# Attention: the softmax shares are turned in 32x32 blocks by VectorE and moved between partitions by SBUF transfers

### What does this kernel compute?

```python
# b = 32 batches of 32 queries; 257 keys; 32 heads of 32 values, 8 key/value heads, each shared by 4 heads
x = x + xattn(layernorm(x), ctx_4096)          # the part that the change touches
x = x + attn(layernorm(x), eta)                # eta = 0 in the data, computed all the same
x = x + top2_of_8_experts(layernorm(x), gate_w, expert_w)

def xattn(query, ctx):
    q, k, v = query @ Wq, ctx @ Wk, ctx @ Wv   # heads split; k and v repeated 4 times
    probs = softmax(q @ k.T * head_dim ** -0.5)
    return (probs @ v) @ Wo
```

### What does the change do?

For all batches but the last two, VectorE turns the normalized shares in 32x32 blocks into a buffer in which the rows of a partition are still in the wrong group of 32 partitions, and sixteen transfers from SBUF to SBUF, 64 KB each, put each block of rows at its keys' partitions. The layout of the turned shares is (head in group, key head, key half, query). The product with the values of those batches stands at step 5 instead of step 2, and one context turn and the subtraction for the values move from step 6 to step 7 of VectorE's list. The last two batches are turned by TensorE as before. Two output-weight tiles lie elsewhere, and four output-weight loads wait for the last context tile too.

```diff
+def values_step(a):
+    return 5 if a < B - 2 else 2
...
-        pT = sh.at("pT", extra + 16 * KB, [P, NG // 2, 4 * P])
+        pT = sh.at("pT", extra + 16 * KB, [P, REP, NG, 2, SQ])
+        blocks = [sh.at("blocks0", extra + 24 * KB, [P, REP, NG, 2, SQ]), sh.at("blocks1", LOW0, [P, REP, NG, 2, SQ])]
...
+        MOVED = B - 2
...
         def copy_turned(eng, copy, a, pair):
-            if a >= 1:
-                eng.wait_ge(pv_done, a)
-            eng.wait_ge(turned, PAIRS * a + pair + 1)
-            copy(pT[:, pair, :], turn_ps).then_inc(turn_copied, 1)
+            eng.wait_ge(pv_done, a)
+            eng.wait_ge(turned, PAIRS * (a - MOVED) + pair + 1)
+            copy(pT[:, :, 2 * pair:2 * pair + 2, :, :].rearrange("p r i c q -> p i c r q"),
+                 turn_ps.rearrange("p (i c r q) -> p i c r q", i=2, c=2, q=SQ)).then_inc(turn_copied, 1)
...
+            def move_blocks(a):
+                sp.wait_ge(blocks_ready, 2 * a + 2)
+                if a >= 1:
+                    sp.wait_ge(pv_done, a)
+                for t in range(4):
+                    for r in range(REP):
+                        sp.dma_start(pT[t * 32:(t + 1) * 32, r, :, :, :].rearrange("p h c q -> p (h c q)"),
+                                     blocks[a % 2][r * 32:(r + 1) * 32, t, :, :, :].rearrange("p h c q -> p (h c q)")).then_inc(blocks_moved[a % 2], 16)
...
                 if b == B - 1:
                     sp.wait_ge(v_done, B - 1)
+                    sp.wait_ge(cT_l_ready, 4 * B)
                     for c in range(EARLY_WO, KC - 1):
                         load_wo(c)
                 load_v_last(b)
                 load_context(b)
+                if 2 <= b:
+                    move_blocks(b - 2)
...
-                    if heads and s in (4, 6):
+                    if heads and s in (4, 6) and b - 1 >= MOVED:
                         copy_turned(act, act.copy, b - 1, s // 2 - 2)
...
+            def turn_blocks(a, j):
+                if a >= 2:
+                    dve.wait_ge(blocks_moved[a % 2], 16 * 4 * REP * (a // 2))
+                dve.wait_ge(prob_ready, 2 * a + j + 1)
+                for c in range(2):
+                    o = dve.transpose(blocks[a % 2][:, :, 4 * j:4 * j + 4, c, :].rearrange("p t h q -> p h t q"),
+                                      prob[:, 4 * j:4 * j + 4, c * P:(c + 1) * P].rearrange("p h (t i) -> p h t i", i=32))
+                o.then_inc(blocks_ready, 1)
...
-                    if s == 6 and b + 2 < B:
-                        turn_context(b + 2, 0)
-                    if rest and s < 2:
+                    if rest and s < 2 and b - 2 >= MOVED:
                         copy_turned(dve, dve.tensor_copy, b - 2, s + 2)
                     if heads and s in (2, 6):
                         normalize(b - 1, s // 4)
-                    if s == 6 and project:
+                    if heads and b - 1 < MOVED and s in (3, 6):
+                        turn_blocks(b - 1, s // 4)
+                    if s == 7 and b + 2 < B:
+                        turn_context(b + 2, 0)
+                    if s == 7 and project:
...
             def times_values(a):
-                pe.wait_ge(turn_copied, PAIRS * (a + 1))
+                if a < MOVED:
+                    pe.wait_ge(blocks_moved[a % 2], 16 * 4 * REP * (a // 2 + 1))
+                else:
+                    pe.wait_ge(turn_copied, PAIRS * (a - MOVED + 1))
...
-                    if s == 2 and rest:
+                    if rest and s == values_step(b - 2):
                         times_values(b - 2)
-                    if rest and s < 2:
+                    if rest and s < 2 and b - 2 >= MOVED:
                         turn_prob(b - 2, s + 2)
-                    if heads and s in (4, 6):
+                    if heads and s in (4, 6) and b - 1 >= MOVED:
                         turn_prob(b - 1, s // 2 - 2)
```

More of the change, by code:

```diff
@@ L209, in attend @@
         kT = sb("kT", [P, 2, 2, SKP], F32)
-        wo_from = [LOW1 + 8 * D * (c + 1) + 4 * D for c in range(EARLY_WO)] + [LOW0, LOW0 + 4 * D, LOW0 + half, LOW0 + half + 4 * D, LOW1 + 4 * D]
+        wo_from = [LOW1 + 8 * D * (c + 1) + 4 * D for c in range(EARLY_WO)] + [extra + 41 * KB, extra + 45 * KB, LOW0 + half, LOW0 + half + 4 * D, LOW1 + 4 * D]
         wo_raw = [sh.at(f"wo_raw{c}", at, [P, D]) for c, at in enumerate(wo_from)]
@@ L249, in attend @@
         turned, turn_copied = sem("turned"), sem("turn_copied")
+        blocks_ready, blocks_moved = sem("blocks_ready"), [sem("blocks_moved0"), sem("blocks_moved1")]
         rsum_ready, prob_ready, pv_done, o_copied = sem("rsum_ready"), sem("prob_ready"), sh.pv_done, sh.o_copied
@@ L456, in _ @@
                         act.activation(kT[:, par, :, 0:2 * P], k_ps[:, :].rearrange("p (j n) -> p j n", j=2), ACT.Copy).then_inc(kT_ready, 1)
-                    if s == 3 and rest:
+                    if rest and s == values_step(b - 2) + 1:
                         act.wait_ge(pv_done, b - 1)
@@ L471, in _ @@
                     if (b, s) == (B + 1, 0):
+                        act.wait_ge(blocks_moved[1], 16 * 4 * REP * (MOVED // 2))
                         act.wait_ge(s_done, 2 * (B - 1))
@@ L693, in turn_prob @@
                 pe.wait_ge(prob_ready, 2 * a + pair // 2 + 1)
-                if a > 0 or pair > 0:
-                    pe.wait_ge(turn_copied, PAIRS * a + pair)
+                if a > MOVED or pair > 0:
+                    pe.wait_ge(turn_copied, PAIRS * (a - MOVED) + pair)
                 for i in range(2):
@@ L711, in times_values @@
                             i = 4 * j + g
-                            o = pe.matmul(o_ps[g * DH:(g + 1) * DH, j * P:(j + 1) * P], v_sb[:, a % 2, c, slot_cols(i)], pT[:, i // 2, (i % 2 * 2 + c) * P:(i % 2 * 2 + c + 1) * P],
+                            o = pe.matmul(o_ps[g * DH:(g + 1) * DH, j * P:(j + 1) * P], v_sb[:, a % 2, c, slot_cols(i)], pT[:, :, i, c, :],
                                           start=(j == 0 and c == 0), stop=(j == 1 and c == 1), skip_group_check=True)
```

### Where does the old version spend its time?

How to read it: one execution, slowest core, us unless ns; L and a number is a source line. 1 busy time by engine, 2 the same in 40 slices (tenths; PEclk the granted TensorE clock), 3 DMA queues, 4 the chain that set the end, 5 groups by cost and what they waited for, 6 DMA issues and landing times.

```text
span 1021.2 us, 22518 instructions
## 1 busy us (share of the span) xinstructions
PE 999.8 (98%) x8259; PEld 882.6 (86%) x8260; DVE 551.8 (54%) x962; ACT 450.4 (44%) x1064; POOL 309.4 (30%) x344
## 2 busy tenths in 40 slices
PE   8999999999999999999999999899998999999996
PEld 8999999999999999999999997677776788888885
DVE  7431165565565655555565566587888144444321
ACT  4321245554455554455554455332324354544421
POOL 2001333333333333333333320244453322222222
PEclk9999999999999999999999999899999999999999
DMA  9303424233242433424235211464448778687232
GB/s 309 108 2 85 97 49 94 62 80 86 56 94 48 94 70 72 92 50 94 56 87 161 63 67 64 122 177 91 118 144 212 243 244 239 196 265 233 51 74 40
DMA packets 70940, 117.05 MB, mean 115 GB/s; under 512 B 13312, under 2 KB 52416, under 8 KB 70848
## 3 DMA queue, kind: packets, MB, share of 16 engines
q1 hardware_dynamic: 63648, 98.96, 35.3%
q0 software_dynamic: 7200, 16.83, 7.8%
HBM read 102.00 MB, written 19.00 MB: 118 GB/s over the span
## 4 chain that ended last, share of the span: by engine, by line
PE 94%; DMA 2%; DVE 1%; issue 1%; POOL 1%; ACT 0%; SPq 0%; POOLq 0%; DVEq 0%; ACTq 0%
PE psum L643 19%; PE psum L1661 19%; PE psum L634 19%; PE psum L606 9%; PE psum L1499 8%; PE psum L698 6%; PE psum L687 4%; PE psum L712 3%; PE psum L1567 2%; PE psum L1576 2%; PE psum L671 1%; PE psum L1533 1%; DMA out_x<-x 1%; DMA xg<-n_scratch,idx 1%; PE psum L1511 1%
## 5 line engine op out<-in xcount | busy, mean ns | idle before, releaser
L347 POOL TENSOR_TENSOR cT_l<-cTr,cT_h 128x512 fp32r<-128x512 f32 x128 | 165.1, 1291 | 342.3 <-ACT cT_h L399 342.3
L450 ACT ACTIVATE psum<-psum,nmax 128x257 f32<-128x257 f32 x256 | 115.0, 449 | 94.5 <-DVE nmax L565 94.5
L634 PE MATMUL psum<-cT_h,wkv_h 128*128 128x256 f32 x512 | 155.1, 303 | 0.0
L643 PE MATMUL psum<-wkv_h,cT_h 128*128 128x256 f32 x512 | 153.6, 300 | 0.0
L643 PE MATMUL psum<-wkv_h,cT_l 128*128 128x256 f32 x512 | 145.0, 283 | 0.0
L643 PE MATMUL psum<-wkv_l,cT_h 128*128 128x256 f32 x512 | 145.0, 283 | 0.0
L634 PE MATMUL psum<-cT_h,wkv_l 128*128 128x256 f32 x512 | 144.9, 283 | 0.0
L634 PE MATMUL psum<-cT_l,wkv_h 128*128 128x256 f32 x512 | 144.7, 283 | 0.0
L565 DVE TENSOR_REDUCE nmax<-psum 128x4 f32<-128x1028 f32 x64 | 78.6, 1228 | 119.7 <-PE psum L687 119.7
L643 PEld LDWEIGHTS psum<-wkv_h,cT_h 128*128 128x128 f32 x512 | 97.9, 191 | 16.2 <-issue 16.2
L1661 PE MATMUL psum<-w_h,rows_h 128*128 x272 | 108.8, 400 | 0.0
(11 more groups left out here) (207 smaller groups left out, 2067.7 us busy)
## 6 DMA issues: line engine op xcount, KB each, us to landing
cx<-in_context SPq DMA_DIRECT2D x128, 256.0 KB, 4.8
raw<-in_expert_w SPq DMA_DIRECT2D x48, 512.0 KB, 7.3
x_in<-in_x SPq DMA_DIRECT2D x16, 512.0 KB, 7.4
expert_raw<-in_expert_w SPq DMA_DIRECT2D x16, 512.0 KB, 8.4
wq_raw<-in_wq SPq DMA_DIRECT2D x8, 512.0 KB, 8.5
v_last<-vlast_scratch SPq DMA_DIRECT2D x32, 128.0 KB, 3.5
wo_raw<-in_wo SPq DMA_DIRECT2D x8, 512.0 KB, 6.4
out_x<-x SPq DMA_DIRECT2D x8, 512.0 KB, 4.1
```

The lines of the kernel that those rows point to most:

```text
L347: pool.tensor_tensor(rest, cTr[m % 2][:, :, :].rearrange("p a n -> p (a n)"), high.bitcast(F32), ALU.subtract).then_inc(cT_l_ready, 1)
L450: act.activation(s_ps[:, g, 0:SK], s_ps[:, g, 0:SK], ACT.Exp, bias=nmax[:, i:i + 1], accum_out=sums[:, i:i + 1]).then_inc(exp_done, 1)
L634: o = pe.matmul(k_ps[:, j * 256:(j + 1) * 256], wkv[w][:, k, j * P:(j + 1) * P], cT[t][b % 2][:, k, :], start=(j == 0 and k == 0 and n == ...
L643: o = pe.matmul(v_ps[:, a * KV:(a + 1) * KV], cT[t][b % 2][:, k, a * P:(a + 1) * P], wkv[w][:, k, KV:2 * KV], start=(a == 0 and k == 0 and ...
```

### What were the times without the change?

| | before |
|---|---|
| time, median of 3 runs | 1022.48 us (1021.71 to 1024.97) |
| the profiled execution | 1022.82 us, span 1021.2 us |
| TensorE busy | 999.8 us, 98% of the span |
| VectorE busy | 551.8 us, 54% |
| ScalarE busy | 450.4 us, 44% |
| GpSimd busy | 309.4 us, 30% |
| granted TensorE clock, mean | 0.993 |
| DMA, mean | 115 GB/s; hardware queue busy 35.3% |
| from 243 to 404 us: VectorE, ScalarE, DMA share | 94.09 us and 83.12 us of 161, 0.33 |

### Did it help?

Change in run time: -0.46%.

The changed kernel took 1020.33 us (median of 20 runs, 1014.93 to 1029.32), the kernel before 1025.22 us (20 runs, 1021.71 to 1028.36). The ratio is 0.9954, with a 95% interval of 0.9935 to 0.9973: about 5 us faster, where 47 had been forecast.

A forecast was written before the change was run, and what follows sets the result against it. TensorE was taken to bound the kernel where the change acts: 1022.5 us, less 52 for the turns removed, plus 3 for the end and 2 for VectorE's order, gives 975 us, range 965 to 1000.

The forecast's parts named there:

- The step that failed: SyncE's move of the blocks: 0.33 us an issue, 5.3 us for sixteen, 8 us with landing; fits with 1.6 us to spare.
- The way to the other side: SyncE's issues cost 0.63 us, the move 12.8 us; TensorE waits 3.2 us in each of 30 batches, 1071 us; slower: 0.11.
- TensorE as the limit, and 52 us for thirty batches: Attention loop: TensorE sets the pace; four groups of turns, 0.43 us each, leave 30 batches, saving 52 us.
- VectorE's order, 1 to 3 us: Second half of a batch: turns and the values' subtraction ahead of the next maximum use up slack, costing 1 to 3 us.
- The room for the move, 9.6 us: Attention loop: the values' product at step 5 comes 9.6 us after the last block is turned.
- The landing, 2.7 us: End of each move: its transfers land in 2.7 us, as the store from SBUF does.
- The end, 3 us given back: End of attention: batch 29's move goes behind four output weights and batch 30's copies wait for its product, costing 3 us.

### Why was the prediction wrong?

**The main cause.** The forecast was 975 us, and 1020.3 were measured. The change took 45 us of TensorE's work away, and most of the gain was eaten by the issues of the transfers. SyncE issues one after another, 0.63 us apart, so the last of sixteen starts 9.5 us after the first and lands 2.0 us later; with the longer issues that most moves have, a move takes 12.2 us on average, and TensorE waits for it at the product of shares and values. With the same bytes moved by eight transfers of 64 partitions instead of sixteen of 32, the kernel took 977.7 us instead of 1020.3, and a batch 14.39 us instead of 15.58. That is what the kernel takes per batch without any moves too (14.38 us). In the profiled executions 34.3 of the 40.5 us between sixteen moves and eight lie in the attention.

**The step that failed** was "an issue by SyncE holds it 0.33 us, so sixteen take 5.3 us, 8 us in all; the move fits, with 1.6 us to spare". The 0.33 us came from a load that stands alone in SyncE's list. The same load takes 0.58 us right behind the moves, and sixteen in a row have a pitch of 0.63 us whether each carries 2 KB per partition or 1 KB (sixteen took 10.8 us on average either way, with a longer issue in most). The four context loads in the trace before, 2.52 us together, had shown this price. The kind of transfer counts as well as the place: the first issue of a move takes 0.54 us though SyncE was idle before it, and the load that takes 0.58 us behind the moves takes 0.44 behind four output-weight loads. What sets the price by kind stays open. The Trainium skill says (DMA: Bandwidth & Descriptors, Issuing engines are not separate DMA queues) that the sequencer's time to initiate a DMA "is usually small relative to the DMA itself". For one of these transfers the trace has 0.63 us of initiating against 2.0 us to the landing, a third. In a row the landings overlap and the initiating adds up, 9.5 us from the first issue to the last against one landing of 2.0 us, so here it is the larger part.

**The way to the other side** named this very price, 0.63 us an issue, and then asked too much for it: a wait of 3.2 us in each batch, 1071 us. TensorE waits 1.1 us in the steady part, 1.3 us over all batches that waited. The excess of the move over the room for it, 12.2 - 10.0 us, is not paid in full in every batch, since the wait at one product also makes the next product later and so gives the next move more room. Told as a ring: from one product through the rest of the projections and the scores, the softmax and the move it runs over two batches and takes 31.0 us, where TensorE's own work for two batches takes 28.8, so it costs (31.0 - 28.8) / 2 = 1.1 us per batch; 15.58 - 14.39 = 1.19 were measured. Moving the product one step later, with the move left as it was, gave 0.64 us per batch and 998.6 us, where half a step of 1.44 us, 0.72, is what a ring over two batches gives back; the moves in that run took 12.4 us instead of 12.2.

**TensorE as the limit, and 52 us for thirty batches:** right as a size. Without the wait a batch takes 14.39 us against 16.16, 1.77 us less, and 53 us in thirty.

**VectorE's order, 1 to 3 us:** nothing was seen of it. With the moves left out and its whole new list in place, the batch ran at TensorE's own pace.

**The room for the move, 9.6 us:** about right, 10.0 us were measured where TensorE didn't wait.

**The landing, 2.7 us:** 2.0 us for 64 KB, 1.9 for 32 KB and 2.9 for 128 KB. The Trainium skill puts the fixed part of a DMA at about 2.0 us (DMA: Bandwidth & Descriptors, Anatomy of one DMA); it says so of the path that GpSimd issues. Of these transfers, which SyncE issues, the two smaller sizes agree with it, and the 2.9 us of 128 KB lie above.

**The end, 3 us given back:** too small. The four batches around the output-weight loads gave back 3.3 us and the end of the attention 2.4. With half the bytes in the moves the former came back, 64.5 instead of 67.9 us. Another 5.1 us went after the attention, in code that is unchanged, a part that the forecast put at nothing. There the first fetch of tokens waits for the last store of normalized rows, which took 16.9 us to land instead of 9.7 and so kept 7.2 us; 2.1 us came back later. The eight loads of expert weights issued before that store took 24.2 us from the first issue to the last landing instead of 15.5. With eight moves the store landed in 10.4 us, and 1.1 us were gained behind the attention. With the product a step later it landed in 10.4 us too, and 2.7 us were lost all the same. These are single profiled executions, and why the loads and the store land later in some of them stays open.

### What carries over to other kernels?

Price a path of many small transfers by issues times their pitch in a row, read from a burst of the nearest kind in the trace and not from a lone issue, and cut the number of transfers before their bytes: eight of 128 KB had landed 7.6 us after the first issue, sixteen of 64 KB after 12.2 us. Then find the ring that such a latency closes and over how many stages it runs: the latency above the room is divided by that number, and moving the consumer later in its stage shortens the ring as a shorter transfer does. Work taken off the busiest engine is worth only what the path that replaces it leaves of it: here 0.58 us per batch of 1.77, until that path was shorter than what the engine still has to do.

### What did the runs show of the hardware that had not been expected?

- A transfer between partitions of SBUF costs its issuer 0.63 us in a row, for 32 KB, 64 KB and 128 KB alike; alone, a load of the last key's values cost 0.33 us, and output-weight loads of 512 KB cost 0.44 us each in a row of four. In many bursts one issue takes 0.9 to 1.8 us, so that eight took 5.0 to 6.5 us and sixteen 10.0 to 11.6.
- TensorE's clock came down after some of its waits for transfers. In the changed kernel the product of shares and values took 1.87 us at 417.78 us, after a wait of 1.80 us, and 1.94 us at 561.44 us, after one of 4.27 us, instead of 1.08, with a granted clock of 0.96 from 400 to 440 us and 0.93 from 541 to 566 us. That is full speed, 2.4 GHz, with stretches at 1.2 GHz in it, after the engine had stood still for the move. Most waits left it full, as one of 1.85 us before the product at 262.34 us did (granted clock 1.00 from 255 to 265 us). With eight moves the clock was full in every 40 us from 200 to 560 us, and 0.82 from 560 to 600 us, where the attention ends.
